# Routed expert rows accumulated into the output by indirect transfers, with the shared second layer ahead of the expert blocks

### What does this kernel compute?

```python
logits = xf @ gate_w.T                      # xf: 2048 x 1024 on a core
scores = sigmoid(logits)
_, topk_idx = top_k(logits + expert_bias, 2)
topk_w = take(scores, topk_idx); topk_w /= topk_w.sum(-1) + 1e-10
gatew = (one_hot(topk_idx, 16) * topk_w[..., None]).sum(1)
for e in range(16):                         # DFF = 512
    h = silu(xf @ w1[e].T + b1[e]) * (xf @ w3[e].T + b3[e])
    y = y + gatew[:, e:e+1] * (h @ w2[e].T + b2[e])
hs = silu(xf @ sw1.T + sb1) * (xf @ sw3.T + sb3)     # 1024 wide
y = y + hs @ sw2.T + sb2
out = x + y
```

### What was edited?

The results of the blocks no longer go through `y_dr`. The shared second layer runs right after the first, its tiles plus residual are stored to `out`, and each block's rows, scaled by their gates at the eviction from PSUM, are added to `out` in memory by an indirect transfer, each waiting for the one before it. The gates reach the slots through three bf16 parts of each (144 more columns in the routing matmul). The cast ahead covers all 8192 columns, so one gather brings a block's hidden weights. The buffers are laid out anew, four result buffers in place of three.

```diff
-AHEAD, AHEAD_DMAS = 7168, 4
+CAST_DMAS = 4
-NY = 3
+NY = 4
-    y_dr = nc.dram_tensor("y_dr", [NSLOT, D], F32, kind="Internal").ap()
...
         def gather_hidden(s):
-            e.indirect_dma_start(out=W13[lane][:, 0:AHEAD], out_offset=None, in_=w13_bf,
+            e.indirect_dma_start(out=W13[lane], out_offset=None, in_=w13_bf,
                                  in_offset=bass.IndirectOffsetOnAxis(ap=widx[:, b:b + 1], axis=0),
                                  bounds_check=lim, oob_is_err=False).then_inc(landed(f"w13_{lane}"), 16)
-            e.indirect_dma_start(out=W13[lane][:, AHEAD:8192], out_offset=None, in_=W["w13b"],
-                                 in_offset=bass.IndirectOffsetOnAxis(ap=widx[:, b:b + 1], axis=0),
-                                 bounds_check=lim, oob_is_err=False).then_inc(landed(f"w13_{lane}"), 16)
...
+        def accumulate_y(s):
+            b = block_of(s)
+            e.wait_ge(*dve.of("yev", s))
+            if s == 0:
+                for ts in range(NTT):
+                    e.wait_ge(landed(f"out{ts}"), 16)
+            else:
+                e.wait_ge(*y_stored(s - 1))
+            e.indirect_dma_start(out=out, out_offset=bass.IndirectOffsetOnAxis(ap=gidx[:, b:b + 1], axis=0),
+                                 in_=ybuf[s % NY], in_offset=None, bounds_check=lim, oob_is_err=False,
+                                 compute_op=ALU.add).then_inc(landed(f"yst{s % NY}"), 16)
...
+        e.wait_ge(*pe.of("sh3", 0, 3, 3))
+        e.dma_start(out=pieces(SW2), in_=pieces(W["sw2"])).then_inc(landed("sw2"), 16)
...
+        gather_output(1)
+        e.wait_ge(landed("ahead"), 16 * CAST_DMAS * NE)
+        e.wait_ge(*pe.of("sh3", 1, 1, 3))
         gather_hidden(0)
...
+        e.wait_ge(*pe.of("sh3", 1, 2, 3))
+        gather_output(0)
+        e.wait_ge(*pe.of("sh3", 1, 3, 3))
         gather_hidden(1)
+        gather_output(2)
+        for ts in range(4):
+            e.wait_ge(landed(f"out{ts}"), 16)
         gather_hidden(2)
...
         for s in range(NBLK):
             if s + 5 < NBLK:
                 e.wait_ge(*pe.of("btr", s + 1))
                 gather_x(s + 5)
+            if s >= 2:
+                accumulate_y(s - 2)
             if s + LANES < NBLK:
                 e.wait_ge(*pe.of("bh", s, 1))
                 gather_hidden(s + LANES)
...
-        for ts in range(NTT):
-            r = ts % 4
-            if ts >= 4:
-                e.wait_ge(*dve.of("yadd2", ts - 4))
-            for c in range(2):
-                at = r * 2048 + c * 1024
-                e.indirect_dma_start(out=yall[:, at:at + 1024], out_offset=None, in_=y_dr,
-                                     in_offset=bass.IndirectOffsetOnAxis(ap=slots_i[:, c * 16 + ts: c * 16 + ts + 1],
-                                                                         axis=0)).then_inc(landed(f"yt{r}"), 16)
...
     def sync_program(e):
...
-        for s in range(NBLK):
-            b = block_of(s)
-            e.wait_ge(*dve.of("yev", s))
-            e.dma_start(out=y_dr[b * 128:(b + 1) * 128, :], in_=ybuf[s % NY]).then_inc(landed(f"yst{s % NY}"), 16)
+        for ts in range(NTT):
+            e.wait_ge(*dve.of("sye1", ts))
+            e.dma_start(out=out[ts * 128:(ts + 1) * 128, :], in_=xres[:, ts * D:(ts + 1) * D]
+                        ).then_inc(landed(f"out{ts}"), 16)
...
     def vector_program(e):
...
-            e.tensor_copy(ybuf[s % NY][:, 0:512], pc[:, :]).then_inc(*dve.tick("yev0", s))
-            e.tensor_copy(ybuf[s % NY][:, 512:1024], pd[:, :]).then_inc(*dve.tick("yev", s))
+            gate = gslot[:, block_of(s):block_of(s) + 1]
+            e.tensor_scalar(ybuf[s % NY][:, 0:512], pc[:, :], gate, None, ALU.mult).then_inc(*dve.tick("yev0", s))
+            e.tensor_scalar(ybuf[s % NY][:, 512:1024], pd[:, :], gate, None, ALU.mult).then_inc(*dve.tick("yev", s))
```

More of the change, by code:

```diff
@@ L55 @@
     "wv": [128, 8192], "woT": [128, 8192],
-    "w13a": [NE * 128, AHEAD], "w13b": [NE * 128, 8192 - AHEAD], "w2": [NE * 128, 4096],
+    "w13": [NE * 128, 8192], "w2": [NE * 128, 4096],
     "sw13": [2, 128, 8192], "sw2": [128, 8192],
@@ L67 @@
 NBLK = (2 * N - NE) // 128 + NE
-NSLOT = NBLK * 128
 NX = 4
-NY = 3
+NY = 4
 MISS = 8192.0
@@ L119, in program @@
     W = {k: nc.dram_tensor(k, shp, F32, kind="ExternalInput").ap() for k, shp in WEIGHT_SHAPES.items()}
-    w13_bf = nc.dram_tensor("w13_bf", [NE * 128, AHEAD], BF16, kind="Internal").ap()
+    w13_bf = nc.dram_tensor("w13_bf", [NE * 128, 8192], BF16, kind="Internal").ap()
     ln2_dr = nc.dram_tensor("ln2_dr", [N, D], BF16, kind="Internal").ap()
-    y_dr = nc.dram_tensor("y_dr", [NSLOT, D], F32, kind="Internal").ap()
     cmv = np.zeros((128, 128), np.float32)
@@ L184, in program @@
     exrow, exsame = s1a[:, 64:64 + NBLK], s1a[:, 128:128 + NBLK]
-    tabs, tabw, tabm = rtmp[:, 0:96], rtmp[:, 96:144], rtmp[:, 144:192]
+    tabs, tabw, tabm = rtmp[:, 0:240], mask2[:, 0:48], mask2[:, 48:96]
+    ghi, gmid, glo = (gstat[:, i * 16:(i + 1) * 16].bitcast(BF16) for i in range(3))
     amask = scr8[:, 1792:1920].bitcast(BF16)
@@ L197, in program @@
     k0 = NR + 66
-    slots_i = keepi[:, k0:k0 + 32]
     gidx = keepi[:, k0 + 32:k0 + 80]
@@ L203, in program @@
     onehot = keepf[0:16, k0 + 512:k0 + 512 + NBLK]
-    assert k0 + 560 <= 1280
+    gslot = keepf[:, k0 + 560:k0 + 560 + NBLK]
+    assert k0 + 608 <= 1280
     b1nat = s1a[0:16, 0:512]
@@ L207, in program @@
     slot_hot = hbuf[:, 0:4096].rearrange("p (c q) -> p c q", q=128)
-    block_hot = warena[:, 16384:16384 + 32 * 96].rearrange("p (c q) -> p c q", q=96)
+    block_hot = fmB[:, 8192:8192 + 32 * 240].rearrange("p (c q) -> p c q", q=240)
     xg = [stage[0][:, :], stage[1][:, :], s1c[:, :].bitcast(BF16), s1a[:, :].bitcast(BF16)]
-    ybuf = [hbuf[:, 0:2048].bitcast(F32), pPT[:, :].bitcast(F32), scr8[:, 1024:2048]]
+    ybuf = [xres[:, (NTT - NY + i) * D:(NTT - NY + i + 1) * D] for i in range(NY)]
     xT = [hbuf[:, 2048:3072], hbuf[:, 3072:4096]]
@@ L214, in program @@
     bsil = [hbuf[:, 5120:5376].bitcast(F32), hbuf[:, 5376:5632].bitcast(F32), scr8[:, 0:128], scr8[:, 128:256]]
-    W13 = [warena[:, 8192:16384], fmA[:, 0:8192], warena[:, 0:8192]]
-    W2 = [warena[:, 16384:20480], fmA[:, 8192:12288], fmA[:, 12288:16384]]
-    SW2 = warena[:, 0:8192]
+    W13 = [fmA[:, 0:8192], warena[:, 0:8192], xres[:, 0:4096].bitcast(BF16)]
+    W2 = [fmA[:, 8192:12288], warena[:, 16384:20480], fmA[:, 12288:16384]]
+    SW2 = warena[:, 8192:16384]
     SHARED_AT = (8192, 0)
-    yall = fmA[:, :].bitcast(F32)
     ssil = [hbuf[:, 4096:5120].bitcast(F32), pPT[:, 0:1024].bitcast(F32)]
-    gateT = [xg[3], xg[0]]
-    b2all = xg[1]
+    gateT = hbuf[0:32, 0:2048]
+    b2all = pPT[:, 1024:2048]
     brow0 = pPT[0:1, 0:1024]
@@ L272, in ybanks, with sybanks @@
         return (psC, psD) if ts % 2 == 0 else (psF, psH)
+    def sybanks(ts):
+        return (psC, psF) if ts % 2 == 0 else (psG, psB)
     wv_nat, wo_t = warena[:, 0:8192], warena[:, 8192:16384]
@@ L399, in cast_ahead @@
         def cast_ahead(x):
-            for c0 in range(0, AHEAD, AHEAD // AHEAD_DMAS):
-                c1 = c0 + AHEAD // AHEAD_DMAS
-                e.dma_start(out=w13_bf[x * 128:(x + 1) * 128, c0:c1], in_=W["w13a"][x * 128:(x + 1) * 128, c0:c1]
+            for c0 in range(0, 8192, 8192 // CAST_DMAS):
+                c1 = c0 + 8192 // CAST_DMAS
+                e.dma_start(out=w13_bf[x * 128:(x + 1) * 128, c0:c1], in_=W["w13"][x * 128:(x + 1) * 128, c0:c1]
                             ).then_inc(landed("ahead"), 16)
@@ L443, in gather_output @@
                                  bounds_check=lim, oob_is_err=False).then_inc(landed(f"w2_{lane}"), 16)
+        def accumulate_y(s):
[9 more added lines that the diff above has]
+                                 compute_op=ALU.add).then_inc(landed(f"yst{s % NY}"), 16)
         for i in range(7):
             e.wait_ge(landed(f"ln2s{i}"), LN2_STORES[i])
+        e.dma_start(out=b2all[0:16, :], in_=W["L0_ffn_b2"]).then_inc(landed("b2"), 16)
+        e.dma_start(out=b2all[16:17, :], in_=W["L0_ffn_sb2"][None, :]).then_inc(landed("b2"), 16)
         e.memset(xg[0], 0.0).then_inc(*pool.tick("xz", 0))
         e.memset(xg[1], 0.0).then_inc(*pool.tick("xz", 1))
+        e.wait_ge(*pe.of("sh3", 0, 3, 3))
+        e.dma_start(out=pieces(SW2), in_=pieces(W["sw2"])).then_inc(landed("sw2"), 16)
         e.wait_ge(*dve.of("gidx"))
@@ L453, in gpsimd_program @@
         e.wait_ge(*dve.of("widx"))
-        e.wait_ge(landed("ahead"), 16 * AHEAD_DMAS * NE)
-        e.wait_ge(*pe.of("sh3", 0, 3, 3))
+        gather_output(1)
+        e.wait_ge(landed("ahead"), 16 * CAST_DMAS * NE)
+        e.wait_ge(*pe.of("sh3", 1, 1, 3))
         gather_hidden(0)
-        gather_output(0)
         e.wait_ge(*pe.of("bsel"))
@@ L482, in gpsimd_program @@
                 gather_output(s - 1 + LANES)
[L483 to L488, removed]
+        accumulate_y(NBLK - 2)
+        accumulate_y(NBLK - 1)
         for i in range(NY):
```

(140 more changed lines are left out.)

5 lines of the change are left out of this document (removed).

### Where does the old version spend its time?

One profiled execution on the slowest core, in us unless ns is written; L12 is line 12 of the kernel. 1 busy time (PEld: TensorE's weight loads), 2 busy tenths in 40 slices (PEclk: granted clock), 3 DMA queues, 4 the chain that ended last, 5 costly groups with the idle time before them and its releaser, 6 DMA issues.

```text
span 875.4 us, 16699 instructions; the slowest of 8 cores (836.8 to 875.4 us)
## 1 busy us (share of the span) xinstructions
PE 720.5 (82%) x6036; PEld 424.1 (48%) x6036; DVE 393.0 (45%) x762; ACT 247.9 (28%) x508; POOL 266.9 (30%) x304
## 2 busy tenths in 40 slices
PE   1467899999799999898887598659889879878983
PEld 1233333334445444444775476547667667653331
DVE  5865734437655476321232133213332333344877
ACT  2567413354442421112232122112222222220000
POOL 0570000000010300042454255435554555314540
PEclk9879999999999999999899899889999999999997
DMA  8999999999979999988669998992792797977997
GB/s 261 261 154 107 110 117 110 105 111 122 145 109 171 140 135 116 110 210 204 155 213 252 209 248 211 266 193 89 234 240 86 222 254 242 231 170 261 304 305 306
DMA packets 54127, 163.92 MB, mean 187 GB/s; under 512 B 19817, under 2 KB 19945, under 8 KB 49440
## 3 DMA queue, kind: packets, MB, share of 16 engines
q0 software_dynamic: 39136, 115.45, 73.4%
q1 hardware_dynamic: 10368, 33.25, 10.5%
q10 hardware_dynamic: 4544, 14.16, 4.4%
HBM read 328.50 MB, written 66.58 MB: 451 GB/s over the span
## 4 chain that ended last, share of the span: by engine, by line
PE 56%; DMA 20%; issue 9%; DVE 8%; POOL 3%; ACT 3%; another core or an unknown queue 0%; DVEq 0%; SPq 0%; ACTq 0%; POOLq 0%
PE psA L539 8%; PE psB L539 7%; DMA warena<-w,hbuf 6%; DMA fmA<-y_dr,hbuf 5%; PE psG L539 4%; DMA fmA<-w,hbuf 4%; DMA warena<-w13b,hbuf 3%; PE psC L551 3%; PE psH L539 3%; PE psD L539 3%; PE psD L552 3%; PE psE L558 3%; PE psF L689 2%; PE psF L551 2%; DMA biasf<-biases 2%
## 5 line engine op out<-in xcount | busy, mean ns | idle before, releaser
L539 PE MATMUL psB<-hbuf,warena 128*128 128x128 bf16 x992 | 64.9, 223 | 13.0 <-issue 7.9
L407 POOL DMA_DIRECT2D warena<-sw x2 | 1.1, 548 | 223.7 <-PE psE L558 223.7
L539 PEld LDWEIGHTS psB<-hbuf,warena 128*128 128x128 bf16 x992 | 59.5, 100 | 19.3 <-issue 17.0
L426 POOL DMA_INDIRECT stage<-ln_dr,hbuf x24 | 24.1, 1006 | 108.8 <-DVE hbuf L1435 58.7
L499 POOL DMA_INDIRECT fmA<-y_dr,hbuf x32 | 33.7, 1053 | 54.9 <-DVE xres L1473 22.5
L1045 ACT COPY hbuf<-psE 128x1024 bf16<-128x1024 bf16 x47 | 48.3, 1027 | 2.2 <-PE psE L558 1.8
L539 PE MATMUL psA<-hbuf,warena 128*128 128x128 bf16 x512 | 35.3, 234 | 13.7 <-DMA warena<-w13b,hbuf 12.2
L558 PE MATMUL psE<-idbf,stage 128*128 128x128 bf16 x304 | 27.1, 235 | 22.8 <-DVE stage L1124 20.9
L1458 DVE SCALAR_TENSOR_TENSOR hbuf<-psB,hbuf 128x128 bf16<-128x128 f32 x32 | 9.8, 347 | 78.2 <-PE psB L539 55.3
L432 POOL DMA_INDIRECT warena<-w_bf,hbuf x31 | 30.6, 988 | 44.6 <-PE psB L539 13.4
L539 PEld LDWEIGHTS psA<-hbuf,warena 128*128 128x128 bf16 x512 | 33.8, 106 | 18.6 <-issue 16.2
(11 more groups left out here) (386 smaller groups left out, 1763.8 us busy)
## 6 DMA issues: line engine op xcount, KB each, us to landing
w_bf<-w13a POOLq DMA_DIRECT2D x64, 448.0 KB, 77.8
y_dr<-hbuf SPq DMA_DIRECT2D x16, 512.0 KB
y_dr<-pPT SPq DMA_DIRECT2D x16, 512.0 KB
out<-xres ACTq DMA_DIRECT2D x16, 512.0 KB, 9.4
y_dr<-scr SPq DMA_DIRECT2D x15, 512.0 KB
warena<-sw POOLq DMA_DIRECT2D x3, 2048.0 KB, 16.9
xres<-x_in SPq DMA_DIRECT2D x4, 1024.0 KB, 25.3
xres<-x_in ACTq DMA_DIRECT2D x3, 1024.0 KB, 18.8
```

What stands on the lines that cost most here:

```text
L426: e.indirect_dma_start(out=xg[s % NX], out_offset=None, in_=ln2_dr, in_offset=bass.IndirectOffsetOnAxis(ap=gidx[:, b:b + 1], axis=0), boun ...
L539: m = e.matmul(ps, l, r, start=first and i == 0, stop=final and i == n - 1)
```

### How fast was the old version?

| | us |
|---|---|
| median of 3 runs | 873.24 (872.15 to 876.22) |
| the profiled execution | 877.19 |
| its span, slowest core (core 1) | 875.4 |
| spans of the 8 cores | 836.8 to 875.4 |
| TensorE busy | 720.5 (82%) |
| VectorE busy | 393.0 (45%) |
| ScalarE busy | 247.9 (28%) |
| GpSimd busy | 266.9 (30%) |

### Faster or slower?

Run time went up by 6.1%.

The changed kernel takes 926.33 us (median of 4 runs, 924.69 to 933.16) beside 874.67 us for the kernel before in the same comparison. The ratio is 1.0606, with a 95% interval of 1.0553 to 1.0659: slower by 6%. The profiled execution has spans of 904.1 to 931.4 us on its 8 cores, and core 1 is again the slowest, so its rows can be laid beside those of before. Beside the first four experiments the kernel before took 878.95 us and beside the fifth 884.15 us; their ratios are to these.

What follows compares the result with a forecast made beforehand. It took DMA to bound the kernel until 378 us, no engine to be full in the blocks, and DMA at about 0.9 in the tail. 430 + 65 + 377 + 10 = 882 us of span; predicted median 880 us, range 852 to 918.

Steps and rivals of the forecast that it cites:

- the sum's line for the blocks: Blocks: lighter stores, added accumulates and held-up weight gathers taken together as leaving them about unchanged, 377 us.
- 63 us of stores: Blocks: 24.6 MB of stores to y_dr leave, some 63 us of 16 DMA engines.
- 10 us of float32 pieces: Blocks: the small float32 pieces of the hidden weights are no longer loaded, about 10 us.
- 86 us of accumulates: Blocks: 16.8 MB of valid rows return as accumulates; if each also reads its destination, 86 us.
- the mechanism: Blocks: each accumulate waits for the one before and holds up weight gathers behind it on GpSimd; no separate size given.
- some 50 us: Blocks of the kernel before: time TensorE spends waiting for weights that come late.
- two passes for an accumulate: Blocks: an accumulate reads its destination as well as writing it, 86 us in all.
- the casts would land near 415 us: Ahead of the blocks: casting all 8192 columns adds 4.2 MB, 37 us, so casts land near 415 and not 378 us.
- 20 us of idle TensorE ahead of the second layer: Before the shared second layer: TensorE finishes the first layer at 410 us and idles about 20 us for shared weights.
- 430 us: Start of the shared second layer, the first term of the forecast sum.
- my own landing time of 434 us: Ahead of the blocks: shared weights, 2.1 MB or 19 us, queue behind the casts and land near 434 us.
- 10 us for one eviction and two accumulates in series: Behind the last block: one eviction and two accumulating transfers in series remain, about 10 us by estimate.

Runs made afterwards that it cites:

- the first four experiments: Changed kernel with two experts' casts moved behind the first shared load, no add, two accumulate targets, or plain stores: 938.39, 886.12, 880.74, 850.4 us.
- the fifth: Changed kernel with only the narrow cast ahead put back, 7168 columns and a second float32 gather per load: 932.92 us, ratio 1.0653.

### Why was the prediction wrong?

**The step that failed is the sum's line for the blocks.** I weighed the traffic that leaves (63 us of stores and 10 us of float32 pieces, in time of 16 DMA engines) against what comes (86 us of accumulates) and took the blocks as unchanged at 377 us. They took 407 us and not 376 us (from the first matmul of block 0 to block 45, median of the cores: 378 us against 340 us). The prediction had named the mechanism, each accumulate waits for the one before and holds up the weight gathers behind it on GpSimd, and gave it no size. Its size is the main cause of the outcome: with odd blocks accumulated into a second tensor, so that each accumulate waits only for the last but one, and with the same bytes and adds, the kernel took 880.7 us and not 926.3 us. GpSimd's waits for landed accumulates fell from 90 us to 22 us. The ratio to the kernel before fell from 1.061 to 1.005, nearly the whole of the loss. With plain stores by another queue in place of all accumulates it took 850.4 us, ratio 0.9715. By the same measure from block 0 to block 45 the blocks then took 310.8 us. So the "unchanged" stood for two large terms and not for a small one: the rest of the change made the blocks 30 us shorter, and the accumulates made them 67 us longer, of which the second target took back 41.5 us.

**Why the chain costs so much.** An accumulate took about 6 us with the queue nearly empty, and a block some 7 us before the change where no wait for weights shows (weight gathers issued at 604.6, 611.4 and 618.5 us); there is little slack already. Among gathers of weights in the same queue, one took 16.6 us, and the next gather of weights could only be issued after it. So loads that could have followed each other closely have gaps between them: the DMA share in the blocks fell from 0.79 (411 to 788 us) to 0.72. Of TensorE's 30 us more in the blocks of this core half is idle time (77 to 91 us) and half slower work: it was busy for 315.7 us and not 300.4 us with about as many matmuls, at a granted clock of 0.91 and not 0.95. Its waits for weights alone grew only from 31.5 to 41 us. The prediction had put them at some 50 us in the kernel before; the rest of the idle time there has mostly no releaser in the profile. The Trainium skill, "DMA: Bandwidth & Descriptors", section "Anatomy of one DMA — SWDGE (gpsimd) path", fits the time of one GpSimd transfer as 2.0 us plus bytes over 436 GB/s, about 3.2 us for 512 KB by an estimate from that page; the transfer without the add took 3.3 us for the last block but one, so the trace agrees, and with the add it took 6.1 us.

**The wait itself could not simply go.** The rows of two blocks can be the same row of the output. "Rules for kernel authors" on the same page of the Trainium skill says that an accumulate beside another access of the same bytes can lose an addition, and to wait for the earlier one's semaphore. No run here tried it without the wait.

**The traffic.** I had counted two passes for an accumulate, 86 us of 16 engines in all. Measured against the kernel with plain stores, the accumulates took 99 us, and the add alone 71 us of them, where one pass of my count is 43 us. So the total was near and the add dearer than the read that I took it for. The traffic is not the main cause, as the second target removed nearly all of the loss with the adds in place. But the add counts as the length of a link: without it, with the single chain, the kernel took 886.1 us, no better than with the adds and two chains. What the adds cost once the chain is gone was not measured by itself; it is a part of the 30 us between two chains and plain stores.

**Ahead of the blocks.** I forecast that the casts would land near 415 us; they landed at 414.5 us. I forecast 20 us of idle TensorE ahead of the second layer, because its weights would come last in the queue. The idle time was there, but at another load: TensorE waited 17.2 us for the first shared weights at 289 us, and none for those of the second layer, which started at 437.9 us, where I had 430 us. So the start of the second layer came out near the forecast partly by luck: the wait stood elsewhere than I had it, and by my own landing time of 434 us the start should have read 434 and not 430. With two experts' casts moved behind that first load, the wait went to the two loads after it (14.9 and 9.6 us) and nothing was won. With the narrow cast put back no such wait was left, so it is the bytes in a stretch of full DMA, as forecast, and not one load's place. Some 8 us of the 26.5 us that the stages ahead had lost, besides the moved layer, stayed even then; the sum had no term for them, and they are not the casts'. Block 0 began 18 us earlier, but the blocks took 21 us more and the whole 932.9 us; so this part, which I booked as a loss, was no net loss.

**The tail.** I forecast 10 us for one eviction and two accumulates in series, an estimate with no row behind it; it was 21 us. The last three accumulates were issued at 909.5, 913.0 and 919.9 us, so three and not two stood in series, and from the issue of the last to the end of the span passed another 11.5 us. With two targets the tail was 12.7 us, so the single chain made some 8 us of it. The last stretch is not the chain's and not the add's: it was 11.9 us with two targets and 11.2 us without the add. What fills it is not shown; with plain stores the whole tail was 6.3 us.

In numbers, my 882 us of span missed 931.4 us by 49 us: 30 us in the blocks (377 for 407.2 us), 11 us in the tail (10 for 21.0 us) and 8 us at the start of block 0 (495 for 503.2 us). The direction was right, though only 7 of the 52 us were forecast; the range (852 to 918 us) was not. The range was too narrow on the upper side because the one term with a known mechanism and no price stood in it as zero.

### What carries over to other kernels?

Transfers that must wait for each other do not belong in a queue that also issues the loads of the critical path; if they have to be there, break the chain by more than one target, and price it as the number of links times latency under load, not as bytes. A second target must still be added to the output at the end; the run with 880.7 us leaves this out, and its cost was not measured. An add in memory that looked cheap by its bandwidth took nearly twice as long to land as the same indirect write without it (6.1 and 3.3 us), and that length stood in every link. A mechanism that a prediction names should stand in the sum with a number, if only a bound: 47 links of 6 us are 282 us in a stage of 376 us, which leaves little room for loads in front of a link.

### What did the runs show of the hardware that was not expected?

The clock made the waits dearer. After 17.2 us of idle TensorE at 289 us its granted clock was 0.53 in the stretch of 290 to 310 us; the next group of 8 matmuls of 512 columns took 3.57 us where the same group took 1.89 us before the change: the lower of the two levels, 1.2 and 2.4 GHz, for a while after the idle time. Over the two groups behind the wait (3.57 and 3.09 us, before twice 1.89 us) this cost 2.9 us on top of the 17.2 us. In the blocks the clock was 0.91 with one chain of accumulates and 0.95 with two.

```profile
305.95 3.57 PE L538 MATMUL psA<-fmA,warena 128*128 128x512 bf16 x8 [17.20 <-DMA warena<-sw]
```

An indirect transfer that adds costs GpSimd 1.60 us to issue; the same without the add costs about 0.97 us, about as the gathers do (0.99 to 1.04 us).
